# A row table in DRAM with a region for each tile, a new order of steps, and a reordered opening in a fused attention and feed-forward kernel

**Profiler page.** How to read it: one execution, slowest core, us unless ns; L and a number is a source line. 1 busy time by engine, 2 the same in 40 slices (tenths; PEclk the granted TensorE clock), 3 DMA queues, 4 the chain that set the end, 5 groups by cost and what they waited for, 6 DMA issues and landing times.

```text
span 255.2 us, 5101 instructions
## 1 busy us (share of the span) xinstructions
PE 209.8 (82%) x1995; PEld 190.1 (75%) x1995; DVE 142.6 (56%) x486; ACT 105.2 (41%) x290; POOL 76.8 (30%) x90
## 2 busy tenths in 40 slices
PE   2696968478768649892999799999979999989995
PEld 1675858367456638882988799888878988889995
DVE  5745979575457545696514754741665454236522
ACT  2146228595532652557012733452282364213310
POOL 3520047543677040048242325045240013000000
PEclk9999999956999977998599999999999999999999
DMA  6988799669942988815795003001300000010001
GB/s 167 264 167 111 188 180 326 180 124 136 240 161 91 249 143 111 132 49 134 160 144 145 5 0 105 0 3 46 100 0 4 0 3 0 3 41 3 0 0 44
DMA packets 64124, 25.25 MB, mean 99 GB/s; under 512 B 55780, under 2 KB 60836, under 8 KB 63524
## 3 DMA queue, kind: packets, MB, share of 16 engines
q1 hardware_dynamic: 60432, 14.07, 27.5%
q0 software_dynamic: 2944, 10.23, 15.5%
q10 hardware_dynamic: 724, 0.62, 0.8%
HBM read 17.83 MB, written 7.08 MB: 98 GB/s over the span
## 4 chain that ended last, share of the span: by engine, by line
PE 44%; DVE 14%; issue 12%; POOL 11%; SPq 7%; ACT 6%; DMA 5%; POOLq 1%; ACTq 0%; DVEq 0%
PE bank L1427 27%; PE bank L1217 6%; POOL far L651 5%; SPq L594 4%; POOL prob L665 4%; DMA early<-in_kb,blk_i 3%; SPq L540 3%; ACT prob L778 2%; DVE prob L1069 2%; PE bank L1374 2%; PE bank L1413 2%; DVE mask L1048 1%; PE bank L1393 1%; PE bank L1206 1%; DVE low_raw L1115 1%
## 5 line engine op out<-in xcount | busy, mean ns | idle before, releaser
L651 POOL DMA_INDIRECT far<-table_rows,place_i x32 | 31.7, 991 | 63.2 <-issue 26.4
L1427 PE MATMUL bank<-xf_high,gu_high 128*128 128x256 f32 x128 | 39.0, 305 | 0.2 <-DVE b_low L1168 0.2
L778 ACT ACTIVATE prob<-prob,ntop,qscale 128x160 f32<-128x160 f32 x64 | 32.4, 508 | 15.9 <-DVE ntop L1075 15.9
L1427 PE MATMUL bank<-xf_high,gu_low 128*128 128x256 f32 x128 | 36.4, 284 | 0.0
L1427 PE MATMUL bank<-xf_low,gu_high 128*128 128x256 f32 x128 | 36.4, 284 | 0.0
L665 POOL TENSOR_TENSOR prob<-prob,rden 128x512 f32<-128x512 f32 x16 | 17.1, 1066 | 61.6 <-DVE rden L1081 61.5
L1105 DVE SCALAR_TENSOR_TENSOR gs<-th,bank 128x256 f32<-128x256 f32 x32 | 13.4, 419 | 26.5 <-ACT th L813 26.1
L1427 PEld LDWEIGHTS bank<-xf_high,gu_high 128*128 128x128 f32 x128 | 24.5, 192 | 1.7 <-issue 1.0
L1374 PE MATMUL bank<-k,prob 128*128 128x128 f32 x64 | 13.1, 340 | 14.7 <-POOL prob L665 14.7
L1427 PEld LDWEIGHTS bank<-xf_low,gu_high 128*128 128x128 f32 x128 | 24.5, 191 | 0.2
L1427 PEld LDWEIGHTS bank<-xf_high,gu_low 128*128 128x128 f32 x128 | 24.4, 191 | 0.0
(11 more groups left out here) (220 smaller groups left out, 527.3 us busy)
## 6 DMA issues: line engine op xcount, KB each, us to landing
table_rows<-early SPq DMA_DIRECT2D x32, 144.0 KB
table_rows<-far_probs SPq DMA_DIRECT2D x2, 512.0 KB, 3.9
gu_raw<-in_Wg SPq DMA_DIRECT2D x2, 512.0 KB, 5.5
gu_raw<-in_Wu SPq DMA_DIRECT2D x2, 512.0 KB, 6.0
d_raw<-in_Wd SPq DMA_DIRECT2D x2, 512.0 KB, 8.9
out<-xs SPq DMA_DIRECT2D x8, 128.0 KB, 1.8
xs<-in_x ACTq DMA_DIRECT2D x1, 512.0 KB, 4.9
xs<-in_x SPq DMA_DIRECT2D x1, 512.0 KB, 5.8
```

What stands on the lines that cost most here:

```text
L651: pool.indirect_dma_start(far[r][:, s, :], None, seen, bass.IndirectOffsetOnAxis(ap=far_i[:, GB * n + s:GB * n + s + 1], axis=0)).then_inc ...
L778: last = act.activation(v, v, ACT.Exp, bias=ntop[r][:, j:j + 1], scale=qscale[:, n, j:j + 1], accum_out=den[r][:, j:j + 1])
L1427: last = pe.matmul(dst, w[a], x[b], start=start and n == 0, stop=stop and n == 2)
```

**Starting point.**

| what | us |
|---|---|
| time, median of 3 | 257.81 |
| range of the 3 | 257.09 to 263.29 |
| span of the profiled execution | 255.2 |
| TensorE busy | 209.8 (82%) |
| VectorE busy | 142.6 (56%) |
| ScalarE busy | 105.2 (41%) |
| GpSimd busy | 76.8 (30%) |

**Computes.**

```python
def attention(x, Wq, Wk, Wv, Wo, q_norm_scale, k_norm_scale, k_blocks, v_blocks, block_tables, kv_lens):
    # H, G, HD = 8, 4, 32; BLOCK 16, WINDOW 128
    q, k, v = heads(x @ Wq.T), heads(x @ Wk.T), heads(x @ Wv.T)
    pos = kv_lens[:, None] + jnp.arange(Tx)
    q, k = rope(rms(q, q_norm_scale), pos), rope(rms(k, k_norm_scale), pos)
    blk = jnp.take_along_axis(block_tables, pos // BLOCK, axis=1)
    k_blocks = k_blocks.at[blk, :, pos % BLOCK, :].set(k.transpose(0, 2, 1, 3))
    v_blocks = v_blocks.at[blk, :, pos % BLOCK, :].set(v.transpose(0, 2, 1, 3))
    k_all, v_all = k_blocks[block_tables], v_blocks[block_tables]
    scores = jnp.einsum('bghtd,bgsd->bghts', qg, k_all) * SCALE
    allowed = (kpos <= pos) & (kpos > pos - WINDOW)
    p = jax.nn.softmax(jnp.where(allowed, scores, -jnp.inf), axis=-1)
    return jnp.einsum('bto,do->btd', merge(p @ v_all), Wo)

def lora_linear(x, W, A, B, adapter_indices):
    return x @ W + (x @ A[adapter_indices]) @ B[adapter_indices]

x = x + attention(x, ...)
x = x + jnp.einsum('bct,bcd->bdt', x, w1[conditions])
x = x + jnp.einsum('bct,bcd->bdt', x, w2[subjects]) + bias[subjects][:, :, None]
h = silu(lora_linear(x, Wg, Ag, Bg, a)) * lora_linear(x, Wu, Au, Bu, a)
x = x + lora_linear(h, Wd, Ad, Bd, a)
```

**Modification.**

`table_rows` gets a region for each of the four tiles, behind the new rows; scatter 2 moves ahead of the d and ad loads in SyncE's queue, and scatter 3 loses its wait for the gathers. The gather of a later pair's group 0 moves behind `den` of group 1, in the start the load of tile 2 moves ahead of the gather of group 1, and the attention stages pt0 to mix stand later among the feed-forward pieces. In the opening, TensorE does filler products on ones, then its transposes ahead of `later_writes`; `blk_rows`, the row numbers, the scale products and the Wo transposes change places, and so do the angle arithmetic, `same` and `rope_table(1)` on VectorE; ScalarE loads its Sqrt table in a dummy activation behind Sin and takes the squares of q's first part ahead of the second root. Left out of the diff below are the new semaphore's declaration, the primer's three columns and the lines of VectorE's angle arithmetic where they stood before.

```diff
@@ -41,7 +41,7 @@
 BELEMS = G * BLOCK * HD
 NEW_ROWS = B * T
 TILE_ROWS = BK * BLOCK
-TILE_AT = np.array([0, TILE_ROWS + B * T])
+TILE_AT = B * T + TILE_ROWS * np.arange(B // BT)
 FF = 1024
 NF = FF // P
 NR = 128
@@ -111,7 +111,7 @@
     g = np.arange(GB * NG)[None, :]
     put(c, C32, "group", s == (g % NG) * GB + g // NG)
     j, o = np.arange(WIDTH)[None, :] // BLOCK, np.arange(WIDTH)[None, :] % BLOCK
-    put(c, C32, "own", (np.minimum(j, OLD - 1) * BT + s % BT) * BLOCK + o + TILE_AT[s // BT % 2])
+    put(c, C32, "own", (np.minimum(j, OLD - 1) * BT + s % BT) * BLOCK + o + TILE_AT[s // BT])
     return a, b, c
 
 
@@ -122,29 +122,28 @@
               + ["down00", "down01", "down10", "down11", "down_lora0", "down_lora1", "tail0", "tail1", "tail2"])
 STAGES = ["kt", "scores", "den", "pt0", "pt1", "pv", "wo", "mix", "xt", "xf"]
 LOOP_ORDER = (
-    [("kt", 0), "lora", "adapt", ("scores", 0), ("mask", 1), "gate0", ("den", 0), "up0", "gate1", "up1",
-     ("pt0", 0), "gate2", ("pt1", 0), "up2", "gate3", ("pv", 0), ("gather", 0), "up3",
-     ("wo", 0), "gate4", ("mix", 0), "up4", "gate5", "up5", ("kt", 1),
-     "gate6", "up6", ("scores", 1), ("mask", 2), "gate7", ("den", 1), "up7", ("xt", 0), ("xf", 0), "down00", "down01", ("pt0", 1),
-     "down10", ("pt1", 1), "down11", "down_lora0", ("pv", 1), ("gather", 1),
+    [("kt", 0), "lora", "adapt", ("scores", 0), ("mask", 1), "gate0", ("den", 0), "up0", "gate1", "up1", "gate2", "up2",
+     ("pt0", 0), "gate3", ("pt1", 0), "up3", ("pv", 0), "gate4", ("wo", 0), "up4", ("mix", 0), "gate5", "up5", ("kt", 1),
+     "gate6", "up6", ("scores", 1), ("mask", 2), "gate7", ("den", 1), ("gather", 0), "up7", "down00", ("xt", 0), ("xf", 0),
+     "down01", ("pt0", 1), "down10", ("pt1", 1), "down11", "down_lora0", ("pv", 1), ("gather", 1),
      "down_lora1", ("wo", 1), "tail0", ("mix", 1), "tail1", ("xt", 1), "tail2", ("xf", 1)])
 
 
 START_ORDER = (
     [("mask", 0), ("kt", 0), ("scores", 0), ("mask", 1), ("kt", 1), ("den", 0), ("high", "a"), ("high", "g0"),
-     ("scores", 1), ("first", 0), ("pt0", 0), ("prod", 0), ("pt1", 0), ("den", 1), ("gather", 0), ("gather", 1), ("load", 2),
+     ("scores", 1), ("first", 0), ("pt0", 0), ("prod", 0), ("pt1", 0), ("den", 1), ("gather", 0), ("load", 2), ("gather", 1),
      ("low", "a"), ("low", "g0"), ("pv", 0), ("pt0", 1), ("wo", 0), ("high", "b0"), ("pt1", 1), ("mix", 0), ("pv", 1),
      ("xt", 0), ("xf", 0), ("low", "b0"), ("wo", 1), ("high", "u0"), ("low", "u0"), ("mix", 1), ("xt", 1), ("xf", 1),
      ("high", "b1")])
 FIRST_ORDER = (
     [("use", "a"), "lora", "adapt", ("low", "b1"), ("mask", 0), ("use", "g0"), "gate0", ("first", 1), ("use", "u0"), ("use", "b1"),
      "up0",
-     ("kt", 0), ("prod", 1), ("scores", 0), ("mask", 1), "gate1", "up1", ("den", 0), "gate2",
-     "up2", ("pt0", 0), ("pt1", 0), ("split", "g1"), "gate3", ("pv", 0), ("split", "u1"), "up3", ("wo", 0), ("use", "g1"), "gate4", ("mix", 0),
-     ("gather", 0), ("load", 3), ("use", "u1"), "up4", ("split", "d0"), "gate5", "up5", ("kt", 1), ("split", "d1"),
-     "gate6", "up6", ("scores", 1), ("mask", 2), "gate7", ("den", 1), ("split", "ad"), "up7", ("xt", 0), ("xf", 0),
-     ("use", "d0"), ("use", "d1"), "down00", "down01", ("split", "bd"), ("pt0", 1), "down10", ("pt1", 1), "down11",
-     ("use", "ad"), "down_lora0", ("pv", 1), ("gather", 1), "down_lora1", ("wo", 1), "tail0", ("mix", 1), "tail1",
+     ("kt", 0), ("prod", 1), ("scores", 0), ("mask", 1), "gate1", "up1", ("den", 0), "gate2", "up2", ("split", "g1"), "gate3",
+     ("split", "u1"), "up3", ("use", "g1"), "gate4", ("pt0", 0), ("use", "u1"), "up4", ("pt1", 0), ("split", "d0"), "gate5",
+     ("pv", 0), "up5", ("wo", 0), ("split", "d1"), ("mix", 0), ("kt", 1), "gate6", "up6", ("scores", 1), ("mask", 2), "gate7",
+     ("den", 1), ("gather", 0), ("load", 3), ("split", "ad"), "up7",
+     ("use", "d0"), ("use", "d1"), "down00", ("xt", 0), ("xf", 0), "down01", ("split", "bd"), ("pt0", 1), "down10", ("pt1", 1),
+     "down11", ("use", "ad"), "down_lora0", ("pv", 1), ("gather", 1), "down_lora1", ("wo", 1), "tail0", ("mix", 1), "tail1",
      ("xt", 1), ("use", "bd"), "tail2", ("xf", 1)])
 
 SPLITS = ("a", "g0", "b0", "u0", "b1", "g1", "u1", "d0", "d1", "ad", "bd")
@@ -155,8 +154,8 @@
 Q_BANKS = (5, 6, 1, 2)
 QT_BANKS = (3, 4, 5, 6)
 MIX_BANKS = ((1, 1), (0, 2))
-SMALL = {"slots": (0, 0, NT), "writer": (0, 4, 8), "later": (0, 8, 24), "pos": (7, 0, NG), "lens": (7, 32, 64), "subj": (0, 64, 96),
-         "scale": (0, 96, 224), "rows": (0, 224, 224 + WIDTH), "place": (0, 400, 400 + B + NG), "bias": (0, 440, 448),
+SMALL = {"slots": (0, 0, NT), "writer": (0, 4, 8), "later": (0, 8, 24), "pos": (6, 0, NG), "lens": (6, 32, 64), "subj": (0, 64, 96),
+         "scale": (7, 352, 480), "rows": (0, 224, 224 + WIDTH), "place": (0, 400, 400 + B + NG), "bias": (0, 440, 448),
          "qscale": (0, 448, 512)}
 
 
@@ -536,7 +536,7 @@
                 for raw, come, out_sem, at in ((k_raw, k_in, k_out, 0), (v_raw, v_in, v_out, KH)):
                     sp.wait_ge(come, 16 * (t + 1))
                     for g in range(G):
-                        lo = int(TILE_AT[t % 2])
+                        lo = int(TILE_AT[t])
                         sp.dma_start(table_rows[lo:lo + TILE_ROWS, at + g * HD:at + (g + 1) * HD].rearrange(
                             "(p o) d -> p o d", o=BLOCK),
                             raw[:, g * BLOCK * HD:(g + 1) * BLOCK * HD].rearrange("p (o d) -> p o d", d=HD)
...
@@ -584,6 +584,7 @@
                     scatter_rows(1)
             gate_up("g1", Wg, 0, upper)
             gate_up("u1", Wu, 1, upper)
+            scatter_rows(2)
             sp.wait_ge(mixer_psum, 2)
             for half in range(2):
                 sp.dma_start(d_raw[:, half * half_d:(half + 1) * half_d].rearrange("p (k d) -> p k d", k=NF // 2),
@@ -594,10 +595,7 @@
                 sp.dma_start(ad_raw[:, k * NR:(k + 1) * NR].rearrange("p (n r) -> p n r", r=RANK),
                              Ad[:, k * P:(k + 1) * P, :].rearrange("n p r -> p n r")).then_inc(w_in["ad"], 16)
             sp.dma_start(bd_raw[:, :], Bd.rearrange("n r f -> (n r) f")).then_inc(w_in["bd"], 16)
-            for t in range(2, NT):
-                for r in R:
-                    sp.wait_ge(kv_in[r], 16 * (GB + 1) * 2)
-                scatter_rows(t)
+            scatter_rows(3)
 
             def store(m):
                 for r in R:
@@ -646,7 +644,7 @@
                 pool.wait_ge(new_out, 32)
                 if t:
                     pool.wait_ge(o_psum, n - 1)
-                seen = table_rows if t % 2 else table_rows[0:TILE_ROWS + NEW_ROWS, :]
+                seen = table_rows[0:NEW_ROWS + (t + 1) * TILE_ROWS, :]
                 for s in range(GB):
                     pool.indirect_dma_start(far[r][:, s, :], None, seen,
                                             bass.IndirectOffsetOnAxis(ap=far_i[:, GB * n + s:GB * n + s + 1], axis=0)
@@ -713,6 +711,7 @@
             act.wait_ge(arg_ready, 1)
             act.activation(trig[:, :, :, :].rearrange("p a g f -> p (a g f)"),
                            rest[:, :, :, :].rearrange("p a g f -> p (a g f)"), ACT.Sin).then_inc(sin_ready, 1)
+            act.activation(primer[:, 1:2], ones[:, 0:1], ACT.Sqrt)
 
             def take_vk(i):
 
@@ -750,8 +749,9 @@
                 last = act.copy(w_vkq[:, :, KV + h * KH:KV + (h + 1) * KH].rearrange("p k (g d) -> p k g d", g=G),
                                 bank[6][:, :].rearrange("p (k g h d) -> p k g h d", k=KD, g=G, h=GS)[:, :, :, h, :])
             last.then_inc(w_ready, 1)
+            square_q(0)
             root(2, KHALF * G, NG * G)
-            for i in range(4):
+            for i in range(1, 4):
                 square_q(i)
             act.wait_ge(w_psum, 3)
             act.copy(w_o[:, :, :].rearrange("p h d -> p (h d)"), bank[7][:, :]).then_inc(w_ready, 1)
@@ -876,6 +876,17 @@
             dve.tensor_tensor(wblk[:, :, :], over(blk[:, BACK:SLOTS], 1, B), over(c3("eye32"), 2, WS), ALU.mult
                               ).then_inc(slot_ready, 1)
 
+            dve.wait_ge(k128_in, 16)
+            dve.wait_ge(pos_psum, 1)
+            dve.tensor_scalar(thresh[:, :], small("lens"), -BIG, BIG * WINDOW, ALU.mult, ALU.add)
+            then(dve.scalar_tensor_tensor(angle[:, :, :], over(small("pos"), 2, HALF), c1("tok"),
+                                          over(c1("freq"), 1, NG), ALU.add, ALU.mult))
+            flat = angle[:, :, :].rearrange("p g f -> p (g f)")
+            t1 = turn[:, :, :].rearrange("p g f -> p (g f)")
+            r2 = rest[:, :, :, :].rearrange("p a g f -> p a (g f)")
+            then(dve.tensor_scalar(t1, flat, 1.0 / TWO_PI, MAGIC, ALU.mult, ALU.add))
+            then(dve.tensor_scalar(t1, t1, -MAGIC, None, ALU.add))
+
             dve.wait_ge(slot_psum, 1)
             dve.tensor_copy(blk_i[:, :], small("slots", BP)).then_inc(blk_ready, 1)
```

(59 more changed lines are left out.)

**Estimate beforehand.** The prediction took three stretches to lose time the change can reach: the opening, the second pair's steps and the loop. 257.8 - 2.5 - 3 - 3.5 - 1.5 + 2 = 249.3; it predicted 249.5 us, range 245 to 255.5.

**Effect.** New time over old: 0.956, so faster.

The changed kernel takes 245.37 us (median of 4, 244.64 to 246.94) against 257.48 us for the kernel before (median of 4, 257.09 to 263.29): a ratio of 0.956, with a 95% interval of 0.951 to 0.960. The profiled executions span 242.8 and 255.2 us. Some executions come out more than 1.5% above the fastest of their kernel, at a lower granted clock, so where a median rests on such runs a figure without them stands beside it.

What follows compares the result with a forecast made beforehand.

Steps and rivals of the forecast that it cites:

- the opening: Kernel start, up to place_i at 34.5 us: early table load and transposes before the wait for later_same save 2.5 us.
- That block: Second pair, GpSimd: gather of tile 2 behind the normalisation and scatter 2 ahead of d and ad loads save 3.5 us.
- The two cures: Second pair: the gather moved behind the normalisation, and scatter 2 moved ahead of the d and ad loads, 3.5 us together.
- The filler in the second pair: Second pair, TensorE: gate3, up3 and gate4 placed before the 4.76 us wait for prob save 3 us.
- The loop: From 126 us on: two more filler pieces before each first wait for prob may halve 3.3 us of waits, saving 1.5 us.
- The 2 us to be given back: Second pair: waits for xs with little filler, and d_raw and ad_raw some 6 us later, cost 2 us.
- the strongest way to the other side: Second pair: d_raw and ad_raw behind scatter 2 hold ScalarE's splits 10 us or more, giving 259 us; no separate chance given.

**Why the prediction was right, and where its terms were wrong.**

The time was forecast at 249.5 us, in a range of 245 to 255.5, and came to 245.37. The direction and the places were right, and the sum was 4 us short: four of its five terms were mis-sized, and the fifth, the opening, had the right size in one profile and half of it when it was changed alone, by a way that was not the forecast one.

**The main cause.** The second pair is the stretch from the first feed-forward's `low_raw` to its `lowd_raw`, 55.58 us before and 48.55 after. In it GpSimd stood 16.51 us in front of the gather of tile 2, whose rows came behind the weight loads in SyncE's queue, and the normalisation of the second group's `prob` stood behind that gather. TensorE waited 4.63 us for it and ran on at a granted clock of 0.50 until 126.5 us, for 5.2 us. With this gather and the load behind it moved after the normalisation, and nothing else changed, the kernel before became 4.6 us faster (ratio 0.982, 0.976 to 0.988): the largest single part of the 12.1 us, and shown by itself. The rest is 3.1 us in the loop's new order, 1.2 in the opening alone, 1.0 to 1.7 in the second pair's new order, and parts that are not told apart. With GpSimd's order and the place of the scatter both undone in the changed kernel, four runs took 248.3 to 252.9 us: 5.9 us more by the medians, 3.7 without the two longest runs, 3.6 by the profiled spans.

**That block was forecast at 3.5 us; it was worth 4.6 by the times and 5.4 by the trace.** The wait of 4.63 us was in the rows, and I priced it below its length. What I left out was the clock behind it: TensorE's products ran at 1.2 GHz instead of 2.4 until 126.5 us. The size differs from execution to execution: with the new opening alone, the same second pair took 52.68 us in the profile instead of 55.58, as the weight loads ahead of the scatter were issued 2.1 us faster and the clock was low for a shorter time. The page "TensorE: Matmul & The Clock Gate" of the Trainium skill (Part 1: The HAM clock gate) says the clock has these two states and falls after idleness; the trace agrees, 0.50 behind the wait and 1.00 where the wait was gone.

**The two cures were forecast as if both were needed.** They are one gain, taken twice. With scatter 2 put back behind the weight loads alone the kernel took 246.42 us, with GpSimd's old order alone 246.86, and by their times neither can be told from the change, though with the old order the second pair's profile has 50.03 us and not 48.55. The early scatter, and with it the four regions that allow it, brings nothing that these runs can show beside the new order: with two regions and the late scatter, GpSimd's one move gave a second pair of 50.20 us; with four regions, the early scatter and GpSimd's new order, but the old places of the stages, it was 50.24.

**The filler in the second pair was forecast at 3 us; it was worth 1.0 to 1.7.** Three pieces of feed-forward, gate3, up3 and gate4, were put ahead of the first wait for `prob`. The step that failed was that the wait would shrink by the length of all three. TensorE waited 4.76 us for `prob` before and 4.25 us for `gu_low`, the low part of gate4's weights, after. Gate4 uses the upper half of the gate weights. ScalarE made their high part only behind the exponentials that `prob` also needed, from 88.80 us on, and VectorE their low part from 90.20, while `prob`'s first part was done at 90.00. With the old places of the stages on the three other engines the second pair took 50.24 us; with the new ones 48.55 in the changed kernel and 49.2 in three variants of it, whose clock was low for as long as in the kernel with 50.24. About 0.7 us of the 1.7 is thus a shorter stretch at the low clock in one execution.

**The loop was forecast at 1.5 us; it was worth 3.1.** A turn took 42.3 us in the six profiled kernels with the new places and 43.8 to 43.9 in the four with the old. I counted only the waits for `prob`, 3.3 us in six from 126 us on, and they did shrink to 1.4 in four, by a little more than the half that was forecast. TensorE's busy time fell too, from 41.31 and 41.12 us in the two turns to 40.65 in each; why was not tried. Waits of 0.8 us in all for VectorE's `top` are gone, but as much (0.9 us) is waited for its `hf` instead. The 1.9 us of waits and the 1.1 of busy time make up the 3.1.

**The 2 us to be given back never came.** The weight loads were indeed issued later, `d_raw` at 89.72 us instead of 82.58, but `ad_raw`'s eight issues took 8.52 us instead of 13.64, and neither `d_low` nor `d_high` waited. TensorE's waits for `xs` from 74 to 130 us are 1.4 us after and 1.0 before. So the strongest way to the other side, 259 us because the later weight loads hold up ScalarE's splits by 10 us, had nothing behind it.

**The opening was forecast at 2.5 us. The profile shows 2.48 at the first feed-forward, but the new opening alone gained 1.2 us (ratio 0.9955, 0.9915 to 0.9994).** The step that failed is that `place_i`, the row numbers, alone held back the first gather. `place_i` came 2.3 us earlier, the first gather 0.3 us. The gather also needs the new rows in `table_rows`: their second half was computed by 28.35 us, issued at 29.07 behind the eight issues of scatter 0 and the first half, and landed 4.35 us later, at 33.42. The page "DMA: Bandwidth & Descriptors" of the Trainium skill (Anatomy of one DMA) says a DMA engine does not wait on semaphores, the issuing sequencer does; the trace agrees, as SyncE issues nothing of scatter 0 until `early` has landed at 16.96 us and starts at 16.98, and everything behind in its queue waits with it: the first half of the new rows, computed by 24.0 us, went out at 28.00. What the opening gained otherwise differs from execution to execution: with it, `low_raw` started between 72.94 and 75.37 us in seven kernels' traces, without it between 75.41 and 76.29 in three. With the old opening put back into the changed kernel, four runs took 247.7 to 252.2 us: it cost 4.9 us by the medians, 2.6 without the two longest runs and 3.0 by the spans. Whether that is more than the 1.2 us alone, and why, stays open.

Term by term, from the profiles: block +1.9 over the forecast, filler -1.3, loop +1.6, nothing given back +2.0, opening 0. The terms sum to 12.7 us, the spans differ by 12.4. That the sum closes so well is partly luck, as the executions that were profiled before and after differ in how long the clock was low; by the repeated times the block is +1.1 and the opening -1.3.

**What to carry to other kernels.**

A wait at the head of an in-order engine is paid by what stands behind it, not by what it waits for: look for short work on the critical path (here 1 us of normalisation) queued behind a fetch that is not needed yet, and move the fetch back before making its data come earlier. Before filler is moved ahead of a wait, ask what each piece itself needs; here the third piece needed the same busy engines, and most of the wait only changed its name. Price a long wait of TensorE with the half-speed products behind it, and from repeated times, not from one pair of traces.

**What was not expected of the hardware.**

A granted clock of 1.00 over the first 13 us is contradicted by the products themselves. The column reads 1.00 there in the kernel before, in the changed kernel and in the one without the filler products. But the transposes of `xs`, at about 10 us, are of the same shape as those of `wq_raw`, at about 22 us, and take 1.5 times as long; from the second to the last of a group they start 0.21 us apart against 0.11, which is the lower clock against the full one. In the changed kernel:

```profile
L1186 PE MATMUL bank<-ones 128*128 128x128 f32 x22 | 5.4, 436 | 1.0 <-POOL ones L617 1.0
L1213 PE MATMUL bank<-k,xs 128*128 128x128 f32 x16 | 3.6, 421 | 0.0
L1265 PE MATMUL bank<-k,wq_raw 128*128 128x128 f32 x4 | 0.6, 272 | 0.0
```

So the filler (the first row) ran at the lower clock and did not end it here: the transposes of `xs` took 421 ns with and without it. With GpSimd's order and the scatter undone, the same filler took 367 ns a product and the transposes behind it 272, the full speed:

```profile
L1212 PE MATMUL bank<-ones 128*128 128x128 f32 x22 | 4.3, 367 | 1.0 <-POOL ones L643 1.0
L1239 PE MATMUL bank<-k,xs 128*128 128x128 f32 x16 | 1.9, 272 | 0.0
```

In two of the six traced kernels with filler products these took 367 ns, in the other four 436, and in none of the four without them were the transposes faster than 406 ns. Whether the filler brings the full clock sooner, and how often, was not tested.

SyncE's eight issues of one scatter took between 8.5 and 12.1 us in the traces, and eight of `ad_raw` between 7.6 and 13.6, with the same bytes each time; an earlier start of the first scatter was eaten by slower issues (11.55 us instead of 10.89), and the first gather moved by 0.13 us only. The table load of 1.28 us was followed by the next activation after 0.02 us. The page "ScalarE: Activation LUTs" of the Trainium skill (What ACT_TABLE_LOAD costs) gives about 1.28 us for the load, with which the trace agrees, and a drain of about 1.38 us beside it, which is not seen here.
